# A two-layer decoder on 8 cores: cross attention laid out in two strips of 64 rows, linear values computed by pairs of chunks, part of each normalisation on ScalarE, and a new order of all calls

## The chip, the cores and the metric

The kernel runs as one program on the 8 cores of a Trainium2 chip. Each core works alone: there is no communication between cores. The metric is the device time in microseconds of the slowest core, as the median of several runs.

## The reference, cut to what matters

A decoder of two layers with pre-normalisation works on x of shape (2, 512, 128). Each layer adds a self attention, a cross attention to a context of 77 tokens, and a feed-forward part:

```
x = x + L0_attn(norm(x))          # 16 heads of 8, 4 key heads, window of 32, rotary
x = x + L0_xattn(norm(x), ctx)    # 16 heads of 8, 77 keys
x = x + L0_ffn(norm(x))           # 128 -> 512 -> 128, gelu
x = x + L1_attn(norm(x))          # linear attention, causal, gated, normalised output
x = x + L1_xattn(norm(x), ctx, mask)
x = x + L1_ffn(norm(x))           # 8 experts, the best one chosen by reconstruction loss
# cross attention:
q = (q_in @ Wq + bq).reshape(bs, q_len, h, d).transpose(0, 2, 1, 3)
k = (k_in @ Wk + bk).reshape(bs, k_len, h, d).transpose(0, 2, 1, 3)
score = jnp.einsum('bhqd,bhkd->bhqk', q, k) / jnp.sqrt(jnp.float32(d))
attn = jax.nn.softmax(jnp.where(mask, -1e30, score), axis=-1)
out = jnp.einsum('bhqk,bhkd->bhqd', attn, v)
```

Four cores share one batch row. Each of them computes nearly the whole chain for all 512 tokens, and only the last part for its own 128 tokens.

## The kernel before, in words

The 512 tokens are two halves of 256, called b = 0 and 1 (two "chunks" of 128 tokens in each, index c). Everything is done once for each half, and the two halves are interleaved so that the engines overlap. Each half has four PSUM banks of its own. All synchronisation is by semaphores written by hand, and the order of the work on each engine is a list of calls written out by hand at the end of each engine's function; an engine executes its list strictly in order.

TensorE's list also has calls `keep_warm(bank, n)` (L1191): n matrix products of zeros with 512 columns that give no result and fill time in which TensorE would otherwise wait.

**Normalisation** (`norm_stats`, `rsqrt_ln`, `normalise`). VectorE takes the statistics of both chunks, ScalarE computes 1/sqrt by a logarithm and an exponential, VectorE applies it to both chunks (L739), TensorE transposes (L1198), ScalarE copies the transposed half out (L429). There are seven such places: LN_ATT0, LN_X0, LN_F0, LN_ATT1, LN_GATE, LN_X1, LN_F1.

**Cross attention.** The 16 heads are four groups g of four. `cross_setup` on VectorE builds `k_stack` (L848): for each group, a block of 128 rows by 4 x 77 columns in which rows 0 to 95 hold three copies of the group's 32 key rows (two high parts and a low part of a split of fp32 into two fp32r numbers), each kept only in the columns of its own head, and rows 96 to 99 hold -1 for the shift. Queries are stacked likewise in `q_stack`, with four projections to each half (`cross_project`, L1204). For each group:

- ScalarE rounds the projected queries (L482), and VectorE writes the low part into rows 32 to 63 (L857).
- `maxima_scores` (L1369): one product of 128 rows and 308 columns for each chunk and group; `cross_maxima` (L865) takes the largest score of each head on VectorE. That is 8 products and 8 reductions to a half.
- `transpose_shift` turns the maxima; `copy_shift` writes four rows for each group into `q_stack`, two groups on ScalarE (L488) and two on VectorE (L871).
- `cross_scores` (L1391): 308 key columns are taken in three parts r; in each, four products of 256 tokens, two to a bank. ScalarE takes the exponential of two at a time (`cross_probs`, L494), six to a half. `cross_sums` (L1412) and `cross_values` (L1400) follow, then `cross_output` (L1208).

**Linear attention** (layer 1). `linear_values(b, n)` is called for each of four chunks of 64 tokens: one product with the running state (L1493, all 128 rows), then 16 small products (L1497, 64 rows by 32 columns of the array, 64 tokens). Even chunks lie on rows 0 to 63, odd ones on rows 64 to 127, and they go to different banks. GpSimd copies `v_heads` (L382) and adds up the states (L396).

Constants come in packs by DMA. `route_table` is six small operations on VectorE that only the last stage needs.

## Time and profile before

| | |
|---|---|
| median of 3 runs | 140.16 us (140.06 to 140.24) |
| the profiled execution | 139.86 us |
| its span on the slowest core (4) | 137.9 us (136.7 to 137.9 over the cores) |
| TensorE products, busy | 131.8 us, 96% of the span |
| VectorE busy | 88.3 us, 64% |
| ScalarE busy | 78.1 us, 57% |
| GpSimd busy | 15.7 us, 11% |
| granted TensorE clock | 1.000 on seven cores, 0.994 on core 1 |
| DMA | 6.00 MB, nearly all in the first eighth of the span |

The span runs from the first to the last instruction of a core; 1.96 us lie around it. A busy TensorE includes the products of zeros. Products are pipelined, so their durations overlap; the pace of a run of them is better read from the chain, where a piece ends when the next begins.

### The profile page before, as it was taken

The page shows a single profiled execution, that of the slowest core. Times are in us where ns is not written, and L with a number is a line of the kernel's source. Part 1 is how long each engine was busy: PE and PEld are TensorE (multiplying, and loading weights), DVE is VectorE, ACT ScalarE, POOL GpSimd, SP SyncE. Part 2 cuts the span into 40 slices and gives each one's busy share as a digit, 9 for nine tenths or more (in the row PEclk, how much of TensorE's full clock was granted, in tenths as well). Part 3 has the DMA queues.
Part 4 walks back from the last instruction along what each step waited for, and adds up shares of the span by engine and source line. Part 5 has one row for each costly group of instructions (what it writes and reads, how often), then busy time and mean ns, then how long its engine had stood idle before and what let it go on. Part 6 is the DMA issues. An engine that isn't in the chain of part 4 may idle for free.

```text
span 137.9 us, 3432 instructions; the slowest of 8 cores (136.7 to 137.9 us)
## 1 busy us (share of the span) xinstructions
PE 131.8 (96%) x1377; PEld 89.5 (65%) x1377; DVE 88.3 (64%) x263; ACT 78.1 (57%) x180; POOL 15.7 (11%) x47
## 2 busy tenths in 40 slices
PE   5999999999999899999999999999999999999990
PEld 2376768768665665669896854885565755559790
DVE  0619999586489994516697869647599963343240
ACT  3136059087552968796979693013574979633250
POOL 7400000000204200020200446000220000000000
PEclk9999999999999999999999999999999999999999
DMA  4999992000000000000000000000000000000000
GB/s 111 154 294 302 370 328 104 7 5 0 2 0 5 0 0 0 5 0 0 0 5 2 0 0 5 0 5 5 0 0 0 0 5 0 0 0 0 5 2 21
DMA packets 2372, 6.00 MB, mean 44 GB/s; under 512 B 411, under 2 KB 948, under 8 KB 2228
## 3 DMA queue, kind: packets, MB, share of 16 engines
q1 hardware_dynamic: 2356, 5.78, 14.0%
q8 instruction: 11, 0.18, 0.5%
q14 instruction: 5, 0.04, 0.1%
HBM read 5.71 MB, written 0.07 MB: 42 GB/s over the span
## 4 chain that ended last, share of the span: by engine, by line
PE 78%; DVE 13%; ACT 4%; issue 2%; POOL 0%; DVEq 0%; ACTq 0%; POOLq 0%
PE bank L1191 12%; PE bank L1204 8%; PE bank L1391 5%; PE bank L1412 4%; PE bank L1400 4%; DVE shift L865 4%; PE bank L1497 3%; PE bank L1369 3%; PE bank L1263 3%; PE bank L1208 3%; DVE q_stack L857 3%; PE bank L1579 3%; PE bank L1278 3%; PE bank L1198 2%; PE bank L1493 2%
## 5 line engine op out<-in xcount | busy, mean ns | idle before, releaser
L1191 PE MATMUL bank<-zeros 128*128 128x512 bf16 x81 | 24.7, 415 | 1.4 <-POOL zeros L339 1.4
L1191 PEld LDWEIGHTS bank<-zeros 128*128 128x128 bf16 x81 | 8.2, 108 | 9.5 <-issue 4.0
L865 DVE TENSOR_REDUCE shift<-bank 128x4 f32<-128x308 f32 x32 | 13.0, 469 | 0.3
L416 ACT ACTIVATE lnv<-mv,eps 128x2 f32<-128x2 f32 x14 | 4.1, 294 | 15.6 <-DVE mv L735 15.6
L368 POOL TENSOR_TENSOR X<-X,rows 128x256 f32<-128x256 f32 x6 | 4.4, 730 | 70.6 <-DVE xn L739 70.6
L1369 PE MATMUL bank<-k_stack,q_stack 128*128 128x308 f32 x32 | 10.7, 379 | 0.4 <-DVE q_stack L857 0.4
L1391 PE MATMUL bank<-q_stack,k_stack 100*103 100x256 f32 (+1 forms) x48 | 10.6, 316 | 0.5 <-DVE q_stack L871 0.3
L482 ACT ACTIVATE q_stack<-bank,pack_b 128x256 fp32r<-128x256 f32 x16 | 7.3, 474 | 5.4 <-PE bank L1204 5.4
L739 DVE TENSOR_SCALAR xn<-X,mv,rstd 128x128 f32<-128x128 f32 x20 | 6.0, 342 | 6.3 <-ACT rstd L419 6.3
L1391 PEld LDWEIGHTS bank<-q_stack,k_stack 100*103 100x103 f32 (+1 forms) x48 | 6.8, 168 | 3.5 <-ACT probs L494 1.2
L1369 PEld LDWEIGHTS bank<-k_stack,q_stack 128*128 128x128 f32 x32 | 5.8, 189 | 4.6 <-DVE q_stack L857 3.1
L732 DVE BATCH_NORM_STATS2 stats<-X 128x6 f32<-128x128 f32 x24 | 5.8, 284 | 4.3 <-DMA X<-in_x 4.0
L1204 PE MATMUL bank<-xnT_row,pack_b 128*128 128x256 f32 x32 | 8.5, 382 | 0.0
L744 DVE TENSOR_TENSOR X<-X,bank 128x256 f32<-128x256 f32 x10 | 4.2, 420 | 6.5 <-PE bank L1208 5.7
L494 ACT ACTIVATE probs<-bank,mask_col 103x512 f32<-103x512 f32 (+1 forms) x12 | 7.8, 684 | 0.8 <-PE bank L1391 0.6
L494 ACT ACTIVATE probs<-bank 103x512 f32<-103x512 f32 (+1 forms) x12 | 6.6, 593 | 1.7 <-PE bank L1391 1.7
L857 DVE SCALAR_TENSOR_TENSOR q_stack<-bank,pack_b,q_stack 32x256 fp32r<-32x256 f32 x16 | 7.2, 474 | 0.6 <-ACT q_stack L482 0.3
L429 ACT ACTIVATE xnT_row<-bank 128x256 f32<-128x256 f32 x10 | 3.9, 386 | 5.8 <-PE bank L1198 5.8
L1400 PE MATMUL bank<-probs,vx 103*32 103x256 f32 (+1 forms) x96 | 7.0, 384 | 0.0
L1412 PE MATMUL bank<-probs,pack_b 103*32 103x256 f32 (+1 forms) x96 | 6.6, 385 | 0.0
L797 DVE TENSOR_REDUCE shift_b<-bank 128x8 bf16<-128x512 f32 x8 | 5.0, 682 | 1.9 <-PE bank L1263 1.9
L1204 PEld LDWEIGHTS bank<-xnT_row,pack_b 128*128 128x128 f32 x32 | 5.5, 190 | 0.7 <-issue 0.4
(205 smaller groups left out, 270.8 us busy)
## 6 DMA issues: line engine op xcount, KB each, us to landing
pack_e<-in_pack_e SPq DMA_DIRECT2D x1, 1038.5 KB, 14.0
pack_b<-in_pack_b SPq DMA_DIRECT2D x1, 756.5 KB, 11.0
pack_b<-in_pack_b SPq DMA_DIRECT2D x1, 516.0 KB, 9.5
pack_c<-in_pack_c SPq DMA_DIRECT2D x1, 514.0 KB, 8.8
pack_d<-in_pack_d SPq DMA_DIRECT2D x1, 481.0 KB, 10.8
pack_a<-in_pack_a SPq DMA_DIRECT2D x1, 453.5 KB, 7.5
pack_a<-in_pack_a SPq DMA_DIRECT2D x1, 336.0 KB, 6.1
pack_m<-in_pack_m SPq DMA_DIRECT2D x1, 328.0 KB, 8.3
```

The costliest lines, as they stand in the source:

```text
L482: act.activation(q_stack[b][:, g, :], bank[b][g][:, 0:T], ACT.Identity, bias=w("b", f"bq{l}")[:, g:g + 1]).then_inc(q_high[b], 1)
L494: act.activation(probs[b][0:hi - lo, 2 * p:2 * p + 2, :], halves(bank[b][1 + p % 2])[0:hi - lo], ACT.Exp, bias=mask_col[0:hi - lo, p // 2: ...
L732: dve.bn_stats(stats[b][:, c, :], norm_source(b, ln)[:, c, :]).then_inc(stats_done[b], 1)
L739: dve.tensor_scalar(norm_target(b, ln, c), norm_source(b, ln)[:, c, :], mv[b][:, c, 0:1], rstd[b][:, c:c + 1], ALU.subtract, ALU.mult).the ...
L857: dve.scalar_tensor_tensor(q_stack[b][low, g, :], bank[b][g][low, 0:T], w("b", f"bq{l}")[low, g:g + 1], q_stack[b][low, g, :].bitcast(F32) ...
L865: dve.tensor_reduce(shift[b][:, c, g, 0:GH], bank[b][g][:, 0:GK].rearrange("p (h k) -> p h k", k=S2), AX.X, ALU.max).then_inc(xa_max[b], 1)
L1191: pe.matmul(target[:, :], zeros[:, 0:P], zeros[:, :], start=True, stop=True)
L1204: return pe.matmul(target, weights, xnT[b][:, NOW], start=True, stop=True)
L1369: pe.matmul(bank[b][g][:, 0:GK], q_stack[b][:, g, tok(c)], k_stack[l][:, g, :, :], start=True, stop=True).then_inc(xa_ps[b], 1)
L1391: mm = pe.matmul(halves(bank[b][1 + p % 2])[0:hi - lo, n, :], k_stack[l][0:STACK, g, :, :].rearrange("p h s -> p (h s)")[:, lo:hi], q_stac ...
L1400: mm = pe.matmul(bank[b][3][WIN * g:WIN * (g + 1), 0:T], vx[l][0:hi - lo, r, g, :], probs[b][0:hi - lo, NG * r + g, :], start=(r == 0), st ...
L1412: mm = pe.matmul(bank[b][0][WIN * g:WIN * (g + 1), 0:T], w("b", "same_head")[0:hi - lo, WIN * r:WIN * (r + 1)], probs[b][0:hi - lo, NG * r ...
```

## The change

**Cross attention in two strips.** Two groups of heads now share one block: group p lies on rows 0 to 63 (the upper strip) and group p + 2 on rows 64 to 127 (the lower one), for p = 0 and 1. Instead of one block of 128 rows there are two keys (`k_high`, `k_low`) and two queries (`q_both`, `q_shift`), whose products are added up in PSUM. A projection now serves two groups, so there are two to a half instead of four. The maxima take two products for each strip, and a reduction covers two banks at once; in layer 1 the mask is added by two more products of bf16. The scores take two products for each group, strips together only in the first part r = 0. The shift is copied once by each of two engines, 16 rows of 512 elements. The exponentials of layer 1 have no bias any more. `k_high` and `k_low` are built on GpSimd (`stack_keys`), not on VectorE.

**Linear values by pairs.** `linear_values(b, m)` does an even and an odd chunk together: first the products with the states, then the small products alternately.

**Normalisation.** VectorE applies chunk 0 and computes `minus_mean`; ScalarE applies chunk 1 (not at LN_GATE).

**Order.** All four lists are rewritten. `keep_warm` products go from 81 to 106. `route_table` goes to the end of VectorE's list. `stack_keys(1)` stands ahead of the copies of `v_heads` and the state sums on GpSimd. TensorE's list can be cut into eight stretches by calls that both versions have:

| stretch, from the first call of one to the first call of the next | keep_warm products before | after |
|---|---|---|
| A: start | 25 | 24 |
| B: `window_scores(1)` | 17 | 23 |
| C: `cross_scores(0, 0, 0, ...)` | 2 | 1 |
| D: `ffn_hidden(0, 0)` | 16 | 24 |
| E: `linear_values(0, 0)` | 15 | 19 |
| F: `cross_project(0, 1, 0)` | 0 | 11 |
| G: `cross_scores(0, 1, 0, ...)` | 3 | 0 |
| H: `transpose_xn(0, LN_F1, 0)` to the end | 3 | 4 |

In stretch A the first transposes stand behind 19 such products instead of 17.

```diff
+            def stack_keys(l):
+                pool.wait_ge(pack_in["b"], 16)
+                pool.wait_ge(k_built[l], 3)
+                pool.tensor_tensor(k_high[l][:, :, :, :],
+                                   kx_high[l][:, :, :].bitcast(F32).unsqueeze(2).broadcast_to([P, NP, GH, S2]),
+                                   w("b", "high_of").unsqueeze(1).unsqueeze(3).broadcast_to([P, NP, GH, S2]), ALU.mult
+                                   ).then_inc(k_built[l], 1)
+                if l:
+                    pool.wait_ge(mask_set, 5)
+                pool.tensor_tensor(k_low[l][:, :, :, :],
+                                   kx_low[l][:, :, :].bitcast(F32).unsqueeze(2).broadcast_to([P, NP, GH, S2]),
+                                   w("b", "low_of").rearrange("p (n h) -> p n h", n=NP).unsqueeze(3)
+                                   .broadcast_to([P, NP, GH, S2]), ALU.mult).then_inc(k_built[l], 1)
...
+            def normalise(b, ln):
+                act.wait_ge(stats_done[b], STATS * (ln + 1))
+                act.activation(norm_target(b, ln, 1), norm_source(b, ln)[:, 1, :], ACT.Identity, bias=minus_mean[b][:, 0:1],
+                               scale=rstd[b][:, 1:2]).then_inc(xn_done[b], 1)
...
+            def cross_queries(b, l, p):
+
+                act.wait_ge(xq_ps[b], NP * l + p + 1)
+                act.activation(q_shift[b][:, p, :], bank[b][p][:, 0:T], ACT.Identity, bias=w("b", f"bq_low{l}")[:, p:p + 1],
+                               scale=w("b", "low_row")).then_inc(q_high[b], 1)
+
+            def copy_shift(b, l):
+
+                act.wait_ge(xa_ps[b], XA_PS * (l + 1))
+                act.activation(q_shift[b][0:SHIFTS, :, :], bank[b][0][0:SHIFTS, 0:T].unsqueeze(1).broadcast_to([SHIFTS, NP, T]),
+                               ACT.Copy).then_inc(sT_done[b], 1)
...
-                act.activation(probs[b][0:hi - lo, 2 * p:2 * p + 2, :], halves(bank[b][1 + p % 2])[0:hi - lo], ACT.Exp,
-                               bias=mask_col[0:hi - lo, p // 2:p // 2 + 1] if l else 0.0).then_inc(xexp_done[b], 1)
+                act.activation(probs[b][0:hi - lo, 2 * p:2 * p + 2, :], halves(bank[b][1 + p % 2])[0:hi - lo], ACT.Exp
+                               ).then_inc(xexp_done[b], 1)
...
+                dve.scalar_tensor_tensor(minus_mean[b][:, :], mv[b][:, 1, 0:1], -1.0, rstd[b][:, 1:2], ALU.mult, ALU.mult
+                                         ).then_inc(stats_done[b], 1)
...
+                dve.tensor_reduce(shift[b][:, c, :, 8 * p + 1:8 * p + 1 + GH],
+                                  two_banks[b][p][:, :, 0:GK].rearrange("p s (h k) -> p s h k", k=S2), AX.X, ALU.max
+                                  ).then_inc(xa_max[b], 1)
...
+            def maxima_scores(b, l, c, p):
                 if c:
-                    pe.wait_ge(xa_max[b], NG * (NC * l + c - 1) + g + 1)
+                    pe.wait_ge(xa_max[b], NP * (NC * l + c - 1) + p + 1)
                 else:
-                    pe.wait_ge(q_low[b], NG * l + g + 1)
-                pe.matmul(bank[b][g][:, 0:GK], q_stack[b][:, g, tok(c)], k_stack[l][:, g, :, :],
-                          start=True, stop=True).then_inc(xa_ps[b], 1)
+                    pe.wait_ge(q_low[b], NP * l + p + 1)
+                if l:
+                    pe.wait_ge(mask_set, 5)
+                    pe.wait_ge(ones_set, 2)
+                    for s in range(2):
+                        pe.matmul(bank[b][2 * s + p][:, 0:GK], ones_b[strip(s), :],
+                                  mask_b[strip(s), :, :].rearrange("p h k -> p (h k)"), start=True, stop=False,
+                                  skip_group_check=True)
+                for s in range(2):
+                    pe.matmul(bank[b][2 * s + p][:, 0:GK], q_both[b][strip(s), p, tok(c)],
+                              k_high[l][strip(s), p, :, :].rearrange("p h k -> p (h k)"), start=not l, stop=False,
+                              skip_group_check=True)
+                for s in range(2):
+                    pe.matmul(bank[b][2 * s + p][:, 0:GK], q_shift[b][strip(s), p, tok(c)],
+                              k_low[l][strip(s), p, :, :].rearrange("p h k -> p (h k)"), start=False, stop=True,
+                              skip_group_check=True).then_inc(xa_ps[b], 1)
...
+            def cross_scores(b, l, r, strips):
...
+                for p in range(NP):
+                    for k, q in ((k_high, q_both), (k_low, q_shift)):
+                        for s in strips:
+                            mm = pe.matmul(halves(bank[b][1 + s])[0:hi - lo, p, :],
+                                           k[l][strip(s), p, :, :].rearrange("p h k -> p (h k)")[:, lo:hi],
+                                           q[b][strip(s), p, :], start=k is k_high, stop=k is k_low, skip_group_check=True)
+                            if p == NP - 1 and k is k_low:
+                                mm.then_inc(xs_ps[b], 1)
...
+            def linear_values(b, m):
...
+                pair = (2 * m, 2 * m + 1)
+                for n in pair:
+                    before = (b, n - 1) if n else (b - 1, NCH - 1)
+                    if before[0] >= 0:
+                        if state_count(*before):
+                            pe.wait_ge(state_sum[before[0]], state_count(*before))
+                        pe.matmul(bank[b][2 + n % 2][:, q_block(m, CH)], state[before[0]][:, before[1], :], qT[b][:, q_block(n, CH)],
+                                  start=True, stop=True)
                 for i in range(4):
                     for g in range(4):
                         h = 4 * g + i
+                        for n in pair:
+                            r = slice(CH * (n % 2), CH * (n % 2) + CH)
+                            mm = pe.matmul(bank[b][2 + n % 2][WIN * g:WIN * (g + 1), q_block(m, CH)], v_heads[b][r, m, h, :],
+                                           causal_p[b][r, m, CH * h:CH * (h + 1)],
+                                           start=((b, n) == (0, 0) and i == 0), stop=(i == 3), skip_group_check=True)
+                            if m == NC - 1 and i == 3 and g == 3:
+                                mm.then_inc((even_ps, pv_ps)[n % 2][b], 1)
...
+            cross_setup(0)
+            cross_setup_values(0)
             normalise_heads(1)
-            cross_setup_values(0)
-            cross_setup(0)
...
             cross_setup_values(1)
-            cross_setup(1)
+            padding_mask()
             add_ffn(1)
             norm_stats(1, LN_ATT1)
+            normalise(1, LN_ATT1)
+            cross_setup(1)
             gram_weights()
-            normalise(1, LN_ATT1, 0)
-            normalise(1, LN_ATT1, 1)
             rotate_both(0)
```

## Rows read from the trace of the kernel before

**Rows 1.** The page: the chain that ended last, by engine.

```profile
PE 78%; DVE 13%; ACT 4%; issue 2%; POOL 0%; DVEq 0%; ACTq 0%; POOLq 0%
```

**Rows 2.** The chain in order of time, core 4: start us, us, what.

```profile
1.39 6.16 PE bank L1191 x17
7.76 0.65 PE bank L1191 x3
...
25.04 1.94 PE bank L1263 x64
...
33.85 1.12 PE bank L1287 x64
...
37.22 0.86 PE bank L1204 x4
...
48.43 0.24 PE bank L1391 x2
...
60.22 1.92 PE bank L1204 x8
...
69.86 1.31 DVE k_stack L848 x2
...
85.84 0.58 PE bank L1497 x32
86.42 0.36 PE bank L1493 x2
...
99.41 1.88 PE bank L1204 x8
...
108.77 0.29 PE bank L1369 x2
...
119.91 0.37 PE bank L1198 x2
```

**Rows 3.** The timeline, core 4: start us, us, engine, line, operation, count.

```profile
27.00 2.48 DVE L797 TENSOR_REDUCE shift_b<-bank 128x8 bf16<-128x512 f32 x4 [1.71 <-PE bank L1263]
34.84 0.60 DVE L739 TENSOR_SCALAR xn<-X,mv,rstd 128x128 f32<-128x128 f32 x2 [0.60 <-ACT rstd L419]
38.20 0.91 DVE L857 SCALAR_TENSOR_TENSOR q_stack<-bank,pack_b,q_stack 32x256 fp32r<-32x256 f32 x2 [0.31 <-ACT q_stack L482]
43.05 2.40 DVE L865 TENSOR_REDUCE shift<-bank 128x4 f32<-128x308 f32 x6
46.65 0.85 PE L1391 MATMUL bank<-q_stack,k_stack 100*102 100x256 f32 x3
107.06 1.03 PE L1391 MATMUL bank<-q_stack,k_stack 100*102 100x256 f32 x4
```

**Rows 4.** Groups by form: busy us, mean ns, idle before.

```profile
L482 ACT ACTIVATE q_stack<-bank,pack_b 128x256 fp32r<-128x256 f32 x16 | 7.3, 474 | 5.4 <-PE bank L1204 5.4
L368 POOL TENSOR_TENSOR X<-X,rows 128x256 f32<-128x256 f32 x6 | 4.4, 730 | 70.6 <-DVE xn L739 70.6
L396 POOL TENSOR_TENSOR state<-state 128x128 f32<-128x128 f32 x6 | 2.7, 455 | 0.9 <-DVE state L906 0.6
L533 ACT ACTIVATE oT<-bank,pack_d 128x256 f32<-128x256 f32 x2 | 1.1, 563 | 3.0 <-PE bank L1198 3.0
L567 ACT ACTIVATE mid<-mid,chosen 128x128 f32<-128x128 f32 x2 | 0.7, 394 | 0.5 <-DVE chosen L1007 0.5
```

**Rows 5.** The timeline, core 4: GpSimd's copies beside a VectorE operation.

```profile
77.69 1.78 POOL L382 COPY win_exp<-v_tok 128x64 f32<-128x64 f32 x4 [11.47 <-DVE v_tok L898]
77.82 0.69 DVE L891 TENSOR_TENSOR by_cos<-probs,pack_a 128x512 f32<-128x512 f32 x1 [0.28 <-ACT probs L511]
...
81.30 0.77 POOL L382 COPY win_exp<-v_tok 128x64 f32<-128x64 f32 x4 [1.83 <-DVE v_tok L898]
```

**Rows 6.** The timeline, core 6, first normalisation beside GpSimd's fills.

```profile
4.63 0.81 DVE L739 TENSOR_SCALAR xn<-X,mv,rstd 128x128 f32<-128x128 f32 x2 [0.66 <-ACT rstd L419]
4.65 0.57 POOL L361 MEMSET shift<- 128x256 f32 x2
```

588 lines of the change are left out of this document (244 added, 344 removed).

## The prediction

> **What bounds the kernel now.** I read the page first, then the chain by engine, the chain in order of time, and for each stretch between two TensorE calls the timeline. The chain by engine [rows 1] gives TensorE 78% and VectorE 13%: TensorE's list sets the end, and where it waits it waits mostly for VectorE. Part of TensorE's time is products of zeros, 0.215 us each at full clock (0.65 for 3) [rows 2]. They cost nothing only while the call behind them would have waited anyway, so the change has to be costed by stretch: TensorE's instructions and fillers on one side, the wait that ends each stretch on the other. The borders on the chain are A 0 to 25.04, B to 46.65, C to 60.22, D to 85.84, E to 99.41, F to 107.06, G to 119.91, H to the end [rows 2, 3].
>
> **The prices.** On TensorE: a projection 0.43 (0.86 for 2), a maxima product of 308 columns 0.145 (0.29 for 2), a score product 0.12 (0.24 for 2), sixteen small linear products 0.58, one state product between them 0.36 [rows 2]. On VectorE: a query operation 0.455, a reduction 0.40 at 308 columns (2.40 for 6) and 0.62 at 512 (2.48 for 4), hence 0.73 at 616 by the same slope; two normalisations 0.60 [rows 3]. No row shows two strips of 64 rows in fp32r at the same time. The nearest is the window values, 32 products alternating between rows 0 to 63 and 64 to 127 with 128 columns: 1.12 us [rows 2], where sixteen linear products with half the columns, all on one side, take 0.58. Four times the column work in 1.9 times the time says that the two sides run side by side. So I take a pair of strips for the price of one (0.145 and 0.12); the other bound is twice that.
>
> **A, -0.3 us.** The first transposes wait for the fillers: the 17 end at 7.55, and two more push them back 0.43. Key projections go from four to two (-0.33) and there is one filler less overall (-0.2). `cross_setup(0)` and its values now stand ahead of `normalise_heads(1)` and take about 1.9 us of VectorE's time there. That pushes TensorE's masks of half 1 to about 22.4, which still leaves `window_scores(1)` at 24.7 instead of 25.04.
>
> **B, -1.0.** VectorE sets this stretch, from the first query operation at 38.20 to the shift. Ahead of the shift of half 0 it loses two of four query operations (-0.91) and trades eight reductions for four (3.20 against 2.92, -0.28); `minus_mean` for one normalisation gives -0.15. Against that, ScalarE has its normalisation between `rsqrt_ln` and the copies of the window outputs, and these delay VectorE's first query by about 0.25; the shift copy has 512 elements instead of 256, +0.1. Sum -1.0. The 6 fillers more (1.3 us) lie in the time that two projections fewer to each half (-1.72) leave.
>
> **C, 0.** TensorE sets it. Score products before: 24 in line. After: 4 slots for r = 0 and 8 for each of the other parts, since `UPPER` and `LOWER` are called one behind the other; 20 slots to a half, 40 in all, so +16 x 0.107 = +1.7 (256 columns at the pace of 512 in 0.215). One filler less, -0.2. Before, its own instructions sum to about 11.4 of 13.6 us, the rest being waits for the last shift copies (VectorE's half of them came a microsecond after the first scores), for maxima and for exponentials. After, 13.2 of instructions and about 0.4 of waits. The gain in waits pays for the products.
>
> **D, +0.5.** Eight fillers more, +1.7; keys and the mask product -0.55. The two `k_stack` operations that stood on the chain (1.31 [rows 2]) leave VectorE, so `add_ffn(1)` comes as soon as the products are there, but ScalarE's inserted normalisations sit between its table loads and silu; net of waits -0.65.
>
> **E, -1.5.** Linear values: before 8 x 0.58 + 7 x 0.36 = 7.2. After four pairs at 0.58 and states at 0.36 + 3 x 0.57 = 2.1, together 4.4: -2.8. Four fillers more, +0.85. Instructions now sum to about 11.4, and 0.6 to 0.7 of waits remain for VectorE's gate, which comes only when both chunks are done: 12.05 against 13.57.
>
> **F, -0.75.** As B: -0.91, -0.28, -0.15; +0.15 for the mask products ahead of the first maxima, +0.1 for the copy, +0.35 because `normalise(1, LN_X1)` now stands behind both query operations. The 11 fillers (2.4 us) fit into the stretch: with them its instructions sum to 6.2 of 6.9 us.
>
> **G, +0.85.** As C, +1.7 of scores, and +0.6 for the mask products of half 1 (4 x 0.145), -0.65 for three fillers, and waits that fall only from 1.3 to 0.5 us. **H, +0.2:** one filler more in a stretch that is full to the end.
>
> ScalarE's normalisation itself: it has a bias and a scale per row. A copy with a scale of 128 elements takes 0.39, and bias and scale together cost 0.09 more than a bias alone (563 against 474 ns) [rows 4], so about 0.45, behind `minus_mean`. From 1/sqrt to both chunks that is 0.65, where VectorE takes 0.64 now. I cost it at nothing on the chain; the bounds are -0.1 and +0.1 for each of six places.
>
> Sum: -0.3 - 1.0 + 0 + 0.5 - 1.5 - 0.75 + 0.85 + 0.2 = -2.0.
>
> **GpSimd.** `stack_keys` is the part that this sum leaves out. A two-input operation takes 455 ns for 128 elements and 730 for 256 [rows 4], so 616 elements take about 1.5 us, and there are two for each layer: 3.0 us. Nothing waits for them (layer 0: ready near 25, wanted near 36; layer 1: ready near 76, and the `v_heads` copies queued behind are wanted at 85). But they read SBUF beside VectorE. [Rows 5] show the two disturbing each other: four copies on GpSimd take 0.77 us alone and 1.78 beside VectorE's sums with two SBUF inputs, while VectorE's own operation keeps its 0.69. [Rows 6] show the reverse: two normalisations take 0.81 instead of 0.60 beside GpSimd's fills. In layer 0 the operations on GpSimd would start at about 21.4, just ahead of `normalise_heads(1)`; in layer 1 at about 73.2, just ahead of `gram_weights` and `rotate_both(0)`. Since a reading operation of GpSimd gave way in [rows 5], I take as likeliest that VectorE loses about one operation's length, 1.5 us, in layer 1, less 0.6 of slack before silu of half 1, and nothing in layer 0: +0.9. The bounds are 0 and 3.6.
>
> The Trainium skill (SBUF — State Buffer, "Who interferes with whom" and "SBUF: two separate sides") states that GpSimd and a VectorE operation with two SBUF inputs, or in a two-port mode, take a shared port pair as an exclusive lock, and the one that comes second is blocked for the whole instruction. The trace agrees for GpSimd as the second. By that rule VectorE pays in both layers, and the first rival below is what comes out.
>
> **Forecast.** Profiled execution 137.9 - 2.0 + 0.9 = 136.8 us of span, with 1.96 around it 138.8; the median of the runs stands 0.3 above the profiled one, so 139.1. I say 139.0. Its own range is 138.3 to 139.8.
>
> **Rivals.**
> - *GpSimd holds VectorE up in both layers (slower).* At 22.4 the first operation of `normalise_heads(1)` finds GpSimd reading until 22.9, then the second product takes the port until 24.8; the query heads are done at 26.4 instead of 24.4, and `window_scores(1)` starts at 26.4, 1.6 later than in the sum. In layer 1 `gram_weights` is cut in two, `rotate_both(0)` starts near 76.9 instead of 74.3, 2.0 after slack. Sum -2.0 + 3.6 = +1.6: 141.8, or 141.0 where VectorE gets in between. It decides from a delay of 2 us in all. For it: [rows 5, 6]. Against: in [rows 5] VectorE lost nothing. Chance 0.22.
> - *GpSimd costs nothing.* -2.0: 138.1. Chance 0.25.
> - *Fillers and waits.* TensorE's fillers grow by 5.3 us, its other work falls by 2.8 (projections -3.4, linear -2.8, keys and mask product -0.9, scores +3.4, masks +1.0). The total can fall only if waits fall by 4.5 us. If only half of that comes, +2.2 on the forecast: 140.3 to 141.3. Chance 0.13.
> - *The strips don't run side by side.* Scores of r = 0 +1.7, maxima behind the first scores +2.3, linear values +2.3: 143 or more. Against it: the window values [rows 2]. Chance 0.06.
>
> The forecast has 0.34. A change within 0.2% (0.3 us) is about what a measurement of this kernel can't tell from none. Faster: 0.33 of the forecast, 0.25, and 0.02 of the fillers' case: 0.60. Slower: 0.21 + 0.09 + 0.06 = 0.36; 0.04 between. The range from 137.0 to 141.8 leaves out the strips' case, the top of the first rival and the bottom of the second.
>
> **What would show it.** Score pieces for one strip on the chain: 0.45 to 0.5 for four products, 0.5 for eight in r = 0. Reductions at 0.73. Pairs of linear values at 0.6 for 64 records. GpSimd's two products near 21.4 and 73.2 at 1.5 us each, and whether `normalise_heads(1)`, the scaling inside `gram_weights` and `rotate_both(0)` are longer than 0.42, 0.22 and 0.69. First scores near 45.3 and 104, plus the delay. The forecast is wrong if these stalls are long, or if fillers end later than what they cover.

## The result: slower by 0.9%

The changed kernel takes 141.37 us (median of 6 runs, 141.01 to 142.0) where the kernel before took 140.12 beside it (140.01 to 140.3). The ratio is 1.0089, with a 95% interval of 1.0063 to 1.0115: 1.25 us slower. Forecast was 139.0, faster. All medians here are of executions in which neither die as a whole showed a lower granted clock. The profiled execution took 141.02, with a span of 139.2 us. TensorE still sets the end, and more so than in [rows 1]. From the page of the changed kernel, its busy times and its chain by engine:

```profile
PE 132.1 (95%) x1470; PEld 88.4 (63%) x1470; DVE 80.8 (58%) x237; ACT 78.5 (56%) x177; POOL 21.4 (15%) x56
...
PE 84%; DVE 11%; issue 2%; POOL 0%; ACT 0%; DVEq 0%; POOLq 0%
...
L897 DVE TENSOR_REDUCE shift<-bank 128x8 f32<-128x616 f32 x16 | 12.2, 795 | 1.9 <-PE bank L1363 1.9
```

GpSimd has no share in the chain, yet without its part the rest of the change comes out faster than the kernel before (experiment 3). Its part has to be looked for in VectorE's rows, in their durations. The timeline of the changed kernel, layer 0, core 7 (start, duration, engine):

```profile
21.81 1.22 POOL L396 TENSOR_TENSOR k_high<-kx_high,pack_b 128x616 fp32r<-128x616 f32 x1 [15.81 <-DVE kx_low L880]
...
22.56 0.75 DVE L827 TENSOR_TENSOR kT_row<-by_cos,rms 128x256 f32<-128x256 f32 x1
...
22.99 1.40 POOL L402 TENSOR_TENSOR k_low<-kx_low,pack_b 128x616 fp32r<-128x616 f32 x1
...
23.23 2.63 DVE L830 SCALAR_TENSOR_TENSOR q_win<-by_cos,gain_group,rms 128x256 f32<-128x256 f32 x4
...
26.01 2.01 PE L1255 MATMUL bank<-kT_row,q_win 32*128 32x64 f32 x64 [0.67 <-DVE q_win L830]
```

`kT_row` takes 0.42 undisturbed and the four `q_win` 1.67; here they take 0.75 and 2.63, so `normalise_heads(1)` loses 1.29 us, and on this core `window_scores(1)` starts at 26.01, not at 24.7 as forecast. The second product takes 1.40 and not 1.22: `kT_row` was there first, and there it was GpSimd that gave way. The same in layer 1, ahead of the rotations:

```profile
75.70 1.22 POOL L396 TENSOR_TENSOR k_high<-kx_high,pack_b 128x616 fp32r<-128x616 f32 x1 [7.77 <-DVE kx_low L880]
75.80 1.21 DVE L974 TENSOR_SCALAR gram_w<-pack_e 128x128 f32<-128x128 f32 x1
...
76.88 1.22 POOL L402 TENSOR_TENSOR k_low<-kx_low,pack_b 128x616 fp32r<-128x616 f32 x1
...
77.18 0.28 DVE L972 TENSOR_TENSOR gram_w<-bank,pack_e 128x128 f32<-128x128 f32 x1
...
77.38 0.80 DVE L974 TENSOR_SCALAR gram_w<-pack_e 128x128 f32<-128x128 f32 x1
...
78.43 0.68 DVE L925 TENSOR_TENSOR by_cos<-probs,pack_a 128x512 f32<-128x512 f32 x1
...
80.66 0.41 PE L1449 MATMUL bank<-ident,kT_row 128*128 128x128 f32 x2 [1.01 <-DVE kT_row L928]
```

Both scalings of `gram_weights` (0.22 each undisturbed) end 0.1 us after a product of GpSimd ends; between them the product with one input in PSUM takes its usual 0.28 beside GpSimd. They lose 1.57 us, `rotate_both(0)` starts at 78.43, and TensorE waits 1.01 for the keys.

Lengths of the stretches, each the median over the eight cores, in us. The column "both late" is the third experiment below and "best" the ninth; "forecast" is the change forecast without GpSimd's part.

| stretch | before | changed | both late | best | forecast | changed, less before |
|---|---|---|---|---|---|---|
| A | 24.49 | 25.52 | 24.85 | 23.84 | -0.3 | +1.03 |
| B | 21.68 | 21.12 | 21.12 | 21.04 | -1.0 | -0.56 |
| C | 13.50 | 13.90 | 13.91 | 13.91 | 0 | +0.40 |
| D | 25.62 | 27.42 | 26.31 | 25.74 | +0.5 | +1.80 |
| E | 13.56 | 13.22 | 13.12 | 13.04 | -1.5 | -0.34 |
| F | 7.72 | 7.19 | 7.19 | 7.19 | -0.75 | -0.53 |
| G | 12.79 | 12.86 | 12.87 | 12.79 | +0.85 | +0.07 |
| H | 17.78 | 17.44 | 17.44 | 17.44 | +0.2 | -0.34 |

A differs by up to 1.6 us between cores of one execution, and the cause is the pace of the first zero products: they start 0.43 us apart and go over to 0.215 (TensorE's two clock levels), and in the changed kernel that comes at 4.4 us on core 1 and at 7.3 on core 2. In the microsecond from 5 to 6 the one works through six of them, the other through three. The first transposes follow the last of these products on every core. From the first transposes to the end of A all cores of a kernel agree within 0.1 us, so prices in A are better read there:

| | before | changed | both late | experiment 6 | experiment 7 | best | experiment 11 |
|---|---|---|---|---|---|---|---|
| first transposes at, median | 6.91 | 7.40 | 7.47 | 7.30 | 6.92 | 6.59 | 7.95 |
| from there to the end of A | 17.59 | 18.12 | 17.38 | 17.26 | 17.38 | 17.26 | 18.24 |

The other stretches repeat within 0.1 us, but for H in the kernel before (17.69 to 18.10) and for E, of which more below.

### The profile page after: what moved, and what is told of

Its sections match the earlier page's. It is cut to its first block, busy times and chain, and to the rows that moved or that the text cites. A ratio compares the mean times of both kernels' runs of the same rounds, so it can differ in the third digit from the quotient of the medians.

```text
span 139.2 us, 3596 instructions; the slowest of 8 cores (137.3 to 139.2 us)
## 1 busy us (share of the span) xinstructions
PE 132.1 (95%) x1470; PEld 88.4 (63%) x1470; DVE 80.8 (58%) x237; ACT 78.5 (56%) x177; POOL 21.4 (15%) x56
## 4 chain that ended last, share of the span: by engine, by line
PE 84%; DVE 11%; issue 2%; POOL 0%; ACT 0%; DVEq 0%; POOLq 0%
PE bank L1183 18%; PE bank L1196 8%; PE bank L1387 6%; PE bank L1397 4%; PE bank L1409 4%; PE bank L1200 3%; PE bank L1190 3%; PE bank L1255 3%; PE bank L1425 3%; PE bank L1578 3%; PE bank L1359 2%; PE bank L1498 2%; DVE q_win L830 2%; PE bank L1363 2%; PE bank L1279 2%
## 5 line engine op out<-in xcount | busy, mean ns | idle before, releaser
L1183 PE MATMUL bank<-zeros 128*128 128x512 bf16 x106 | 30.4, 407 | 1.4 <-POOL zeros L355 1.4
L1183 PEld LDWEIGHTS bank<-zeros 128*128 128x128 bf16 x106 | 10.5, 103 | 12.2 <-issue 4.6
L535 ACT ACTIVATE probs<-bank 103x512 f32<-103x512 f32 (+1 forms) x24 | 13.0, 593 | 5.7 <-PE bank L1387 5.7
L897 DVE TENSOR_REDUCE shift<-bank 128x8 f32<-128x616 f32 x16 | 12.2, 795 | 1.9 <-PE bank L1363 1.9
L1387 PE MATMUL bank<-q_both,k_high 64*103 64x256 f32 (+1 forms) x48 | 8.9, 315 | 0.0
L1387 PE MATMUL bank<-q_shift,k_low 64*103 64x256 f32 (+1 forms) x48 | 8.1, 276 | 0.0
L1387 PEld LDWEIGHTS bank<-q_both,k_high 64*103 64x103 f32 (+1 forms) x48 | 5.5, 163 | 3.4 <-ACT q_shift L529 1.7
L1359 PE MATMUL bank<-k_high,q_both 64*128 64x308 f32 x32 | 7.0, 393 | 0.1
L523 ACT ACTIVATE q_shift<-bank,pack_b 128x256 fp32r<-128x256 f32 x8 | 4.4, 557 | 4.8 <-PE bank L1196 4.8
L947 DVE TENSOR_TENSOR win_probs<-bank,pack_d 128x512 f32<-128x512 f32 x8 | 5.1, 684 | 1.4 <-PE bank L1474 1.4
L460 ACT ACTIVATE xn<-X,minus_mean,rstd 128x128 f32<-128x128 f32 x10 | 4.9, 491 | 1.7 <-DVE minus_mean L774 1.7
```

Of the source, the lines that this page charges most:

```text
L460: act.activation(norm_target(b, ln, 1), norm_source(b, ln)[:, 1, :], ACT.Identity, bias=minus_mean[b][:, 0:1], scale=rstd[b][:, 1:2]).then ...
L535: act.activation(probs[b][0:hi - lo, 2 * p:2 * p + 2, :], halves(bank[b][1 + p % 2])[0:hi - lo], ACT.Exp).then_inc(xexp_done[b], 1)
L897: dve.tensor_reduce(shift[b][:, c, :, 8 * p + 1:8 * p + 1 + GH], two_banks[b][p][:, :, 0:GK].rearrange("p s (h k) -> p s h k", k=S2), AX.X ...
L947: dve.tensor_tensor(causal_p[b][:, :, REP * CH * g:REP * CH * (g + 1)] .rearrange("p j (i q) -> p j i q", i=REP), bank[b][g][:, :].rearran ...
L1183: pe.matmul(target[:, :], zeros[:, 0:P], zeros[:, :], start=True, stop=True)
L1359: pe.matmul(bank[b][2 * s + p][:, 0:GK], q_both[b][strip(s), p, tok(c)], k_high[l][strip(s), p, :, :].rearrange("p h k -> p (h k)"), start ...
```

## Experiments

Each ran beside the kernel before, on the same chip. A ratio is to the kernel before, with its 95% interval. A difference between two of the kernels is one of their medians, some of them from two chips; the kernel before stood at 139.99 to 140.16 beside all of them.

**1 to 3. When GpSimd builds the stacks.** One, then the other, then both builds are moved to a later time, on the same engine. In the third both edits stand together:

```
+            pool.wait_ge(q_done[1], REP)
             stack_keys(0)
...
             add_bias(1, LN_F0)
-            stack_keys(1)
...
                     pool.tensor_tensor(state[b][:, n, :], ...
+            stack_keys(1)
             pool.wait_ge(bv_added, 1)
```

Layer 0 late. 

> The changed kernel, with GpSimd's two products of layer 0 held back until the last query head of half 1 is written; all else as it is. Theory 'GpSimd's lock': the products then run near 25 to 27.5 beside TensorE's window work and VectorE's next reductions; the key head takes 0.42 again instead of 0.75, the four query heads 1.67 instead of 2.63, window_scores(1) starts near 24.9 instead of 26.0 and the stretch to it shrinks by 0.9 to 1.1 us. Of that the whole kernel keeps most: 140.4 (ratio to the changed kernel's 141.37 of 0.993). Rival 'order and fillers': the four start fillers and the calls moved ahead of the heads are what makes this stretch long; then window_scores(1) stays at 25.7 or later and the time at 141.2 to 141.5.

Layer 1 late. 

> The changed kernel, with GpSimd's two products of layer 1 placed behind the state sums (wanted only at the projections of layer 1, near 99). Theory 'GpSimd's lock': gram_weights falls by 1.5 us (the two scalings of 1.21 and 0.80 back to 0.22), rotate_both(0) starts near 76.9 instead of 78.4, the stretch between ffn_hidden(0,0) and linear_values(0,0) shrinks by 1.2 to 1.6, and the time is 140.0 (139.8 to 140.3) if the products disturb nobody in their new place; up to 0.5 more if they lengthen VectorE's masks of the linear products. Rival 'order and fillers': this stretch is set by TensorE's own calls and fillers, and the time stays at 141.1 to 141.5.

Both late. 

> Both moves together. Theory 'GpSimd's lock': the sum of the two, 139.0 (138.7 to 139.5), faster than the kernel before by 0.7 to 1.4 us, since every other part of the change then stands without its price. Rival 'order and fillers': 141.0 or more; in between (140.0 to 140.6) if a delay in layer 0 is taken up by waits in the second stretch, which VectorE sets anyway.

Measured: 140.60 us (1.0029, 1.0015 to 1.0044), 140.32 (1.0014, 0.9997 to 1.0031) and 139.42 (0.9953, 0.9939 to 0.9967). Against the changed kernel's 141.37 that is -0.77, -1.05 and -1.95: the two prices add up, and without them the rest of the change is faster than the kernel before. The first two came out 0.2 to 0.3 above what was expected, the third inside its range. Behind the first transposes A loses 0.74 us of its length, and D 1.11, which is 1.85 of the 1.95. The timeline of the third, core 3:

```profile
22.38 0.42 DVE L828 TENSOR_TENSOR kT_row<-by_cos,rms 128x256 f32<-128x256 f32 x1
22.72 1.67 DVE L831 SCALAR_TENSOR_TENSOR q_win<-by_cos,gain_group,rms 128x256 f32<-128x256 f32 x4
...
24.47 1.22 POOL L396 TENSOR_TENSOR k_high<-kx_high,pack_b 128x616 fp32r<-128x616 f32 x1 [18.55 <-DVE q_win L831]
...
25.09 2.01 PE L1256 MATMUL bank<-kT_row,q_win 32*128 32x64 f32 x64
...
74.91 0.22 DVE L975 TENSOR_SCALAR gram_w<-pack_e 128x128 f32<-128x128 f32 x1
...
75.97 0.68 DVE L926 TENSOR_TENSOR by_cos<-probs,pack_a 128x512 f32<-128x512 f32 x1
...
86.32 1.89 DVE L948 TENSOR_TENSOR win_probs<-bank,pack_d 128x512 f32<-128x512 f32 x3 [0.29 <-PE bank L1475]
86.39 1.22 POOL L396 TENSOR_TENSOR k_high<-kx_high,pack_b 128x616 fp32r<-128x616 f32 x1
```

The same products on the same engine, but VectorE's rows have their undisturbed durations again. In layer 0 the heads are done at 24.39 and TensorE comes to `window_scores(1)` at 25.09: the loss of 1.29 first uses up such slack, which is why A keeps only 0.74 of it. In layer 1 GpSimd now works while VectorE reads one operand from PSUM (`win_probs`): each of the three takes its usual 0.68, and the product 1.22.

**4. The collision alone, in the kernel before.** Four products of 616 elements on GpSimd that nobody reads, at the same two places:

```
+            pool.wait_ge(win_max[0], KVH)
+            extra_products(0)
...
+            pool.wait_ge(stats_done[1], 2 * NC * (LN_ATT1 + 1))
+            extra_products(1)
```

> The kernel before, with four products of 616 elements added on GpSimd that nobody reads: two released by the last window maxima of half 0, just ahead of normalise_heads(1), and two by the last mean and variance of half 1 ahead of layer 1's attention, just ahead of gram_weights. Theory 'GpSimd's lock': VectorE's operations with two SBUF inputs wait for whole products: normalise_heads(1) 1.0 to 1.3 longer, gram_weights 1.5 longer, the time 140.1 + 2.0 = 142.1 (141.3 to 142.9). Rival: the stretches have slack and the order of the change costs the time; then the kernel stays at 140.0 to 140.5.

Measured: 149.94 us (1.0695, 1.0677 to 1.0712), far more than expected. Seven cores of the profiled execution have spans of 139.8 to 141.1, with A 2.2 (1.9 of it behind the first transposes) and D 1.0 longer than before: about 3 in all, more than the 2.0 expected, by the mechanism expected. The eighth has 148.2. Core 5's timeline shows the price, core 4's what the eighth pays on top:

```profile
19.72 2.73 POOL L378 TENSOR_TENSOR extra<-ctxT,pack_b 128x616 f32<-128x616 f32 x2 [14.43 <-DVE shift_b L815]
...
19.92 3.60 DVE L808 SCALAR_TENSOR_TENSOR q_win<-by_cos,gain_group,rms 128x256 f32<-128x256 f32 x4
```

```profile
26.54 1.02 PE L1270 MATMUL bank<-pack_m 128*128 128x512 bf16 x4 [1.95 <-DVE rows L861]
...
27.49 3.48 PE L1281 MATMUL bank<-kT_row,q_win 32*128 32x64 f32 x64
```

The four query heads take 3.60 instead of 1.67, and the 1.93 is what A loses. On core 4 TensorE waited 1.95 us for VectorE, and by the table of stretches of time below (third to last column: granted clock) it worked at 0.50 afterwards, its 1.2 GHz level, in 28 to 34; the window scores took 3.48 instead of 2.0.

```profile
24.00:26.00 2.00, 0.59 (x3) 0.09 (x1) 1.97 (x6) 0.82 (x2) 0.00 (x0) 1.00 0.01 4
...
28.00:30.00 2.00, 2.00 (x44) 2.00 (x43) 0.00 (x0) 0.00 (x0) 0.00 (x0) 0.50 0.00 0
```

That makes B 2.9 us longer on this core. The clock fell a second time, from 96.0 to 106.3, and E is 4.1 longer. No wait stands ahead of this second fall: TensorE is in the middle of `linear_values`, whose sixteen products then take 1.08 us instead of 0.65:

```profile
97.96 1.08 PE L1515 MATMUL bank<-win_probs,win_exp 64*32 64x64 f32 x32
```

So the collision's own price is shown, about 3 us here. The rest of the 9.8 came on the one core whose clock fell twice, which neither theory had. The first fall came behind the longer wait; whether the second has to do with it is not shown.

**5. What the pairs are worth.** With both builds late, `linear_values` goes through one chunk after the other again:

```
-                for i in range(4):
-                    for g in range(4):
-                        h = 4 * g + i
-                        for n in pair:
+                for n in (2 * m, 2 * m + 1):
...
+                    for i in range(4):
+                        for g in range(4):
```

> The kernel with both of GpSimd's builds late (139.42 us), with linear_values going through one chunk after the other again, as in the kernel before, all else as it is. It asks what the pairs are worth: forecast 2.8 us, while the trace shows 0.79 to 0.85 us for a pair's 64 records where 0.58 was forecast, and 0.4 to 1.0 us without work in the middle of linear_values(1,1). Theory 'a pair costs 1.4 chunks and TensorE then runs into its instruction fetch': sixteen products take 0.58 again, the stall goes, and the stretch E grows by only 0.3 to 0.9 us: 139.7 to 140.3. Rival 'the pairs bring what was forecast and other waits ate it': then E grows by 2 us or more: 141.4. Rival 'the pairs bring nothing': 139.3 to 139.5.

Measured: 141.39 us (1.0088, 1.0073 to 1.0103), 1.97 more than with pairs. But that is two things. On cores 0, 2 and 4 the clock stays at full and E takes 14.07, against 13.1 with pairs; on the other five it takes 15.4. Core 6's stretches of time:

```profile
92.00:94.00 2.00, 2.00 (x91) 1.68 (x83) 0.93 (x5) 0.50 (x2) 0.00 (x0) 1.00 0.00 0
94.00:96.00 2.00, 2.00 (x61) 1.45 (x51) 0.58 (x2) 0.09 (x1) 0.00 (x0) 0.84 0.04 8
96.00:98.00 2.00, 2.00 (x9) 1.60 (x8) 0.76 (x5) 0.53 (x2) 0.00 (x0) 0.50 0.00 0
```

TensorE shows no wait there, and the clock falls all the same. At full clock the pairs are worth 0.95 us beside the typical core with pairs (13.12), and 1.9 beside a core with pairs that doesn't stop in E (12.2, experiment 10). The measured time is the one that the rival named (141.4), but of the 2.3 us that E grows on five cores 1.3 is the clock, which no theory had. The first theory's growth of E (0.3 to 0.9) is nearly that of the three cores at full clock, and as it said they don't stop in `linear_values`.

**6. Where the normalisation stands.** With both builds late, VectorE normalises both chunks again, without `minus_mean`:

```
-                act.activation(norm_target(b, ln, 1), ..., ACT.Identity, bias=minus_mean[b][:, 0:1],
-                               scale=rstd[b][:, 1:2]).then_inc(xn_done[b], 1)
...
-                if ln == LN_GATE:
+                if True:
                     dve.tensor_scalar(norm_target(b, ln, 1), ...
```

> The kernel with both builds late (139.42), with both chunks of every layer norm normalised on VectorE again, and no minus_mean. The forecast had ScalarE's part at nothing, within 0.1 each way for six places. The trace shows 0.17 for minus_mean and 0.49 for ScalarE's normalisation where VectorE takes 0.30 for a second one. Theory 'worth nothing': 139.2 to 139.6. Rival 'ScalarE's normalisation is late and delays six transposes by 0.1 to 0.2 each': 138.6 to 138.9. Rival 'it relieves VectorE where it sets the end (cross stretches)': 139.8 to 140.3.

Measured: 138.69 us (0.9903, 0.988 to 0.9927), -0.73, the time of the second theory. D falls by 0.57, A behind the first transposes by 0.12; the cross stretches hardly move (B -0.09, G -0.08). So it is one long delay and not six short ones. The 0.49 of the operation is not the loss; what is queued ahead of it is. In the changed kernel, core 7, ahead of `transpose_xn(1, LN_ATT1)`:

```profile
74.06 0.20 ACT L456 ACTIVATE rstd<-lnv 128x2 f32<-128x2 f32 x1
74.28 1.28 ACT L448 ACT_TABLE_LOAD   x1
...
75.58 0.60 ACT L552 ACTIVATE probs<-bank 128x512 f32<-128x512 f32 x1
...
76.07 0.48 ACT L460 ACTIVATE xn<-X,minus_mean,rstd 128x128 f32<-128x128 f32 x1
...
76.61 0.44 PE L1190 MATMUL bank<-ident,xn 128*128 128x128 f32 x2
```

and in this kernel, core 3:

```profile
73.05 0.20 ACT L457 ACTIVATE rstd<-lnv 128x2 f32<-128x2 f32 x1
...
73.55 0.34 DVE L761 TENSOR_SCALAR xn<-X,mv,rstd 128x128 f32<-128x128 f32 x1
...
75.33 0.38 PE L1172 MATMUL bank<-ident,xn 128*128 128x128 f32 x2
```

From the start of `rstd` to the end of the second chunk it is 2.49 us with ScalarE, which loads the table of silu and computes the first silu in between, and 0.84 with VectorE.

**7 and 8. Zero products.** With both builds late, four fewer ahead of the first transposes, and, in another kernel, the eight of D left out that the change adds:

```
-            keep_warm(bank[1][3], 11)
+            keep_warm(bank[1][3], 7)
             transpose_xn(0, LN_ATT0, 0)
```

```
-            keep_warm(bank[1][3], 7)
+            keep_warm(bank[1][3], 3)
             transpose_xn(1, LN_ATT1, 0)
...
-            keep_warm(bank[1][1], 7)
+            keep_warm(bank[1][1], 3)
             linear_products(1)
```

The start. 

> The kernel with both builds late (139.42), with four zero products fewer ahead of the first transposes (7 instead of 11, 15 in all; the kernel before had 17). Theory 'the start fillers end later than what they cover': the first transposes come up to 0.9 us earlier, as far as x and its normalisation are there, and the kernel gains 0.2 to 0.6: 138.8 to 139.2. Rival 'x and the normalisation set the first transposes': 139.3 to 139.5. Rival 'the clock': with fewer products at the start the granted clock rises later and the kernel is slower, 139.8 or more.

Stretch D. 

> The kernel with both builds late (139.42), with the eight zero products that the change adds to the stretch from ffn_hidden(0,0) to linear_values(0,0) left out (four ahead of transpose_xn(1,LN_ATT1), four ahead of linear_products(1)). Theory 'TensorE's list sets this stretch, fillers included': up to 1.7 us less, 137.7 to 138.6. Rival 'VectorE sets it (rotations, causal masks) and the fillers lie in its waits': 139.2 to 139.6. Rival 'the clock': the granted clock falls in the longer waits, as it fell on one core of the kernel before with products added, and the kernel is slower by 1 us or more.

Measured: 138.72 us (0.9901, 0.9888 to 0.9914), -0.70; the first transposes come 0.55 earlier, and behind them nothing changes; and 139.50 (0.9957, 0.9941 to 0.9972), no difference, D -0.16. At the start the products were what the transposes waited for. In the changed kernel, core 7, the normalised chunks are there at 5.38 and the transposes start at 7.89:

```profile
1.39 6.66 PE L1183 MATMUL bank<-zeros 128*128 128x512 bf16 x19 [1.39 <-POOL zeros L355]
...
4.89 0.49 ACT L460 ACTIVATE xn<-X,minus_mean,rstd 128x128 f32<-128x128 f32 x1 [0.23 <-DVE minus_mean L774]
...
7.89 0.38 PE L1190 MATMUL bank<-ident,xn 128*128 128x128 f32 x2
```

Four products at 0.215 are 0.86. In D eight of them are worth 0.16 in the stretch and nothing in the time, so they lie almost wholly in waits, and eight fewer cost no clock either.

**9. Both gains together.** Experiments 6 and 7 in one kernel, both builds late. 

> The kernel with both builds late (139.42), with VectorE normalising both chunks (alone worth -0.73) and four start products fewer (alone worth -0.70). If the two gains are independent, 138.0 (137.8 to 138.2). If both only move the same first transposes, where each gave its share of stretch A (-0.33 and -0.55), 138.3 to 138.6.

Measured: 137.96 us (0.9841, 0.9822 to 0.986). The two gains add up (-0.73 and -0.70, together -1.46), and this kernel beats both: 2.2 us less than the kernel before, 3.4 less than the changed one.

**10 and 12. The time without work in `linear_values(1, 1)`.** In the changed kernel TensorE stops in the middle of a call that waits for nobody. Core 7 first; core 1, in the same execution, doesn't stop:

```profile
94.24 0.34 PE L1498 MATMUL bank<-win_probs,win_exp 64*32 64x64 f32 x16
95.34 0.71 PE L1498 MATMUL bank<-win_probs,win_exp 64*32 64x64 f32 x48 [0.76 <-issue]
```

```profile
93.27 0.86 PE L1498 MATMUL bank<-win_probs,win_exp 64*32 64x64 f32 x64
```

It is tied to a place in TensorE's list, not to data: with four zero products fewer ahead of it the rest behind the stop has 44 records and not 48, with eight fewer 40 (experiments 7, core 5, and 8, core 3):

```profile
93.20 0.68 PE L1499 MATMUL bank<-win_probs,win_exp 64*32 64x64 f32 x44 [0.42 <-issue]
```

```profile
93.62 0.65 PE L1499 MATMUL bank<-win_probs,win_exp 64*32 64x64 f32 x40 [0.97 <-issue]
```

The DMA records show instruction packets: 16 KB on one queue, which keep pace with TensorE's list, and 8 KB on another. That the latter belong to the other engines was the guess; the experiments bear it out for one packet of GpSimd's and one of VectorE's. The two experiments, both on top of experiment 9, lengthen these engines' lists in places where their engines are idle, to move their packets away from TensorE's:

```
+            for _ in range(16):
+                pool.wait_ge(ones_set, 2)
...
+            for _ in range(24):
+                dve.wait_ge(zeros_set, 1)
```

GpSimd's alone. 

> The same kernel as the one above it in this call, with 16 waits on a count long reached added to GpSimd's list ahead of its copies of the value heads, where it idles for some 10 us. It asks what the 0.4 to 1.0 us without work in linear_values(1,1) are. Theory 'two instruction fetches in a row': TensorE's list of 16 KB is fetched late where an 8 KB packet of another engine goes out just ahead of it (in all cores of all runs with the stall, and in none without), and that packet is GpSimd's. Longer lists move its border to an earlier time: the 8 KB packet near 89.7 moves ahead of 86, the stall goes on all eight cores, stretch E shrinks by 0.4 to 0.7 and the time by as much: 137.4 to 137.8 if the other is at 138.0. Rival 'the packet belongs to VectorE or ScalarE': it stays, and nothing changes. Rival 'TensorE's fetch alone is too slow for pairs': the packet moves and the stall stays.

VectorE's too. 

> The kernel with GpSimd's list lengthened (138.15; its 8 KB packet went from 84 to 81, another one near 88 stayed and came just ahead of TensorE's on four of eight cores, which are the four with the stall), with 24 waits on a count long reached added at the start of VectorE's list, where it waits some microseconds for x. Theory 'two instruction fetches in a row, and the second is VectorE's': the packet near 88 moves to 80 to 85, the stall goes on all eight cores, the stretch E is 12.4 to 12.6 on all of them (12.71 in the median before, up to 13.3 on the cores with the stall), and the time, which the slowest core sets, falls to 137.4 to 137.8. Rival 'it is ScalarE's': nothing changes, 138.0 to 138.3. Rival 'the packet moves but the stall stays': then the order of the packets is not its cause.

Measured: 138.0 us (0.9838, 0.9815 to 0.986) and 137.85 (0.9838, 0.9804 to 0.9873): by the time no different from experiment 9. The traces say more. GpSimd's longer list moved one packet from 84 to 81; the one near 88 stayed, so it was not GpSimd's. VectorE's longer list moved that one to between 82.5 and 83.9. Four cores of eight stopped in each, seven in experiment 9. Bytes of all queues in 40 slices from 82 to 92 in experiment 10, core 7, which stops, and core 5, which doesn't (66 is a packet of 16 KB, 33 one of 8 KB):

```profile
GB/s 0 0 0 0 0 66 0 0 0 0 0 0 0 0 0 0 0 0 0 0 0 0 0 33 66 0 0 0 0 0 0 0 0 0 0 0 0 0 0 66
```

```profile
GB/s 0 0 0 0 0 66 0 0 0 0 0 0 0 0 0 0 0 0 0 66 0 0 0 33 0 0 0 0 0 0 0 0 0 66 0 0 0 0 0 0
```

TensorE's second packet comes 4.8 us after its first on the one, and 3.4 on the other. Over the changed kernel and its ten variants with pairs, 88 cores: 68 stop, and on all of them these two packets are 4.3 to 5.3 us apart; on the 20 that don't, 3.3 to 3.7. On 62 of the 68 an 8 KB packet goes out less than a microsecond ahead of the late one, on none of the 20. But in experiment 12 four cores stopped with no such packet there. E has a median of 12.2 us on cores that don't stop and 13.3 on those that do. What makes the packet late stays open, and so does whether the late packet is what stops TensorE, though the two never come apart. The neighbour's packet near it was not the cause: taking it away did not end the stops.

Another neighbour is a lead that was not followed. In eight of these kernels GpSimd's 8 KB packet goes out just ahead of TensorE's *first* packet of the two, and 58 of 64 cores stop. In experiments 10, 11 and 12 it does not, and 10 of 24 stop (4, 2 and 4). That is one profiled execution of each kernel.

**11. The same work on VectorE.** In the changed kernel VectorE makes the two products of each layer itself, behind `cross_setup`, in place of GpSimd:

```
             cross_setup_values(0)
+            stack_keys(0)
             normalise_heads(1)
...
             cross_setup(1)
+            stack_keys(1)
             gram_weights()
```

> The changed kernel (141.37), with the two products of each layer's key stacks made by VectorE itself in the same place, right behind cross_setup, and none by GpSimd. The kernel before paid VectorE 1.5 us for its own two products of the same size. Theory 'where they stand is all GpSimd's engine saves nothing there': VectorE waits about as long for GpSimd as it would work itself, so the time is 141.2 to 141.7. Rival 'the lock costs more than the work': 140.6 or less. Rival 'GpSimd did save part of it': 142.0 or more, as each layer's stretch grows by another 0.3 or more.

Measured: 141.90 us (1.0105, 1.0077 to 1.0134), between the two expectations: 0.5 more than the changed kernel, with overlapping intervals. The median of A is 0.66 longer, but 0.55 of that is the pace of the zero products at the start; behind the first transposes A is 0.12 longer, and D is 0.10 shorter. The timeline of core 6:

```profile
23.08 0.79 DVE L875 TENSOR_TENSOR k_high<-kx_high,pack_b 128x616 fp32r<-128x616 f32 x1
23.78 0.80 DVE L881 TENSOR_TENSOR k_low<-kx_low,pack_b 128x616 fp32r<-128x616 f32 x1
24.83 1.67 DVE L814 SCALAR_TENSOR_TENSOR q_win<-by_cos,gain_group,rms 128x256 f32<-128x256 f32 x4
```

VectorE needs 0.79 and 0.80 for the products where GpSimd needs 1.22 and 1.40, and its heads have their undisturbed 1.67 again. So in both layers it made next to no difference whether VectorE did this work itself or stood waiting for it.

## Why the prediction was wrong

**The step that failed: the term for GpSimd, +0.9, which measured 1.95.** The forecast put the collision at nothing in layer 0 and at 0.9 in layer 1. Moving the builds gives 0.77 and 1.05 us, and 1.95 together. The error was in the reading of [rows 5]: VectorE keeps its 0.69 beside GpSimd's copies there, and from that it was taken that GpSimd's reading operation gives way. That row shows only who came second. In both places of the change GpSimd came first, and VectorE's operations with SBUF operands stood until its product ended.

The Trainium skill (SBUF — State Buffer, "SBUF: two separate sides") states that GpSimd and a VectorE operation in a two-port mode, or with two SBUF inputs beside a GpSimd operation that reads SBUF, take one port pair as an exclusive lock: the one that starts first has it for its whole instruction, and the other blocks. The trace of the changed kernel agrees in both layers: 1.21, 0.75 and 2.63 for VectorE's operations that came second, 1.40 for the GpSimd product that did, and the usual 0.28 for the operation with one input in PSUM.

The first rival described this rightly, with its mechanism and its rows. Its price of 3.6 was too high, since VectorE got in between the two products, and part of what it lost was hidden (1.29 lost in A and 0.74 kept, 1.57 and 1.11 in D). That its range, 141.0 to 141.8, holds the measured time is luck: the price was 1.6 too high and the rest of the sum 1.3 too low.

**With that price right the forecast would have been 140, no change.** -2.0 + 1.95 is about zero, and the measured +1.25 needs 1.3 more. The same 1.3 stands between the forecast without GpSimd (-2.0) and the kernel with both builds late (-0.7). By the table of stretches it is a balance: E came out 1.1 us longer than forecast, A 0.7, B and C 0.4 each, D and F 0.2 each; G came out 0.8 and H 0.5 shorter. The third rival (only half of the waits fall) named this kind of miss, with 2.2. Three parts of it were measured:

- *ScalarE's normalisation, costed at nothing with bounds of 0.1 for each place:* 0.73 (experiment 6), most of it in D (0.57). The duration was nearly right (0.49 against 0.45). What was left out is the queue: a table load of 1.28 and a silu of 0.60 in D, a square of 0.60 in A, stand between `rstd` and it. The forecast had named the table loads in D, for silu's sake, and not asked what they do to the normalisation behind them.
- *Stretch A:* the two added start products were costed at +0.43, and the first transposes come 0.49 later. The -0.3 for the whole of A therefore asked for -0.7 behind them, and with both builds late -0.21 is what there is. That the products of the start are price and not cover holds for the older ones too (0.70 for four), but two of those four the kernel before had as well: that gain is no miss of this term.
- *The stop in TensorE's list, in E,* which no step of the forecast had: 1.1 us on the cores that stop.

The kernel of experiment 9 takes 138.0, and the forecast's sum without GpSimd gives 138.1. That is a coincidence: experiment 9 takes back a part of the change and two older start products, and the sum has errors that cancel.

**Stretch by stretch.** B: about half of the forecast gain (-0.56). A reduction of 616 elements takes 0.795 and not 0.73, which is 0.26 for the four ahead of the shift; the rest of the miss was not tested. F: -0.53 of -0.75, with the same four reductions. C: +0.4 instead of 0; the gain in waits was smaller than the added products, and of the working's own terms 11.4, +1.7 and -0.2 make 12.9, not the 13.2 that it goes on with. G: +0.07 instead of +0.85. There the score products cost less than forecast: `UPPER` and `LOWER` called one behind the other overlap as `BOTH` does where both exponentials are done. The timeline of the changed kernel, core 7, in G:

```profile
112.14 0.38 PE L1387 MATMUL bank<-q_both,k_high 64*103 64x256 f32 x2
112.25 0.39 PE L1387 MATMUL bank<-q_shift,k_low 64*103 64x256 f32 x2
112.37 0.38 PE L1387 MATMUL bank<-q_both,k_high 64*103 64x256 f32 x2
112.49 0.39 PE L1387 MATMUL bank<-q_shift,k_low 64*103 64x256 f32 x2
112.80 0.64 PE L1409 MATMUL bank<-probs,pack_b 102*32 102x256 f32 x8
```

Eight products of both strips in 0.65 us, where the forecast had 8 x 0.12. So the strips do run side by side, as taken from the window values of [rows 2], and the fourth rival is out. H came out at -0.34, 0.5 better than forecast; nothing here tested why.

**E: -0.34 of -1.5.** A pair of linear values takes 0.79 to 0.86 and not 0.58, so the pairs themselves bring less. Other parts of the stretch were put too high by nearly as much, for on the cores that don't stop E is 12.2, where the forecast had 12.05; which parts was not tested. The rest is the stop in TensorE's list, 1.1 us on six cores of the eight.

**D: +1.80.** With both late +0.69, with VectorE normalising +0.12: the forecast's +0.5 lies between. Eight fillers at 1.7 us were put into that sum; experiment 8 gives 0.16 for them. They were cover and not price, so that the sum came near was luck: gains of about as much did not come.

## What to carry to other kernels

An engine that has no share in the chain can still be the cause: look at the durations of the same operation with and without its neighbour at work, and move the neighbour's work to where the other reads PSUM or has nothing to do before moving it to another engine; the same products on the same engine cost 1.95 us less at another time, while giving them to VectorE in the old place gained nothing. An operation that kept its time beside a neighbour may only have come first. Price an operation that changes engine from the moment its input is there to its end, with everything queued ahead of it on the new engine, table loads above all, not by its own duration. Fillers have to be told apart one group at a time: four at the start were worth 0.7 us, eight in D nothing.

## What the runs showed of the hardware

- GpSimd's product of 616 elements holds VectorE's scaling with a single SBUF input (0.22) as well as its products with two (0.42): they last until GpSimd's ends, 0.75 to 1.21. The other way round, GpSimd's product behind a VectorE operation takes 1.40 instead of 1.22. VectorE's products with one input in PSUM pass beside it (0.28).
- TensorE can stop in a call that waits for nothing. On 68 of 88 cores it stopped for 0.4 to 1.0 us in a stretch of dense small products (136 matrix products and their weight loads, 2.8 us where it doesn't stop), at a fixed place in its list, and on these cores alone one instruction packet of 16 KB was sent 4.3 to 5.3 us after the one before instead of 3.3 to 3.7. E is 1.1 us longer with it. That the list had run dry fits these rows; no experiment shows it. The Trainium skill (Runtime: NRT & Kernel Launch, "Instruction fetch mechanics") states blocks of 16 KiB, 256 instructions, fetched by the sequencer's own queue while the current block runs, the cost mostly hidden. The trace agrees on the size of TensorE's packets; the other queue's are 8 KB, and if the stop is the fetch, its cost isn't hidden here.
- Behind a wait of 1.95 us the granted clock of one core fell from 1.00 to 0.50, which cost 2.9 us. On the same core it fell again in `linear_values`, at 4.1 us, and in experiment 5 it fell there on five cores of eight: each time TensorE showed no wait at all, and the sixteen-product calls went one side at a time. That order alone is not enough: the kernel before has it too, and kept 1.00 there on all eight cores.
- At the start zero products are 0.43 us apart and then 0.215, and the change came at 4.4 us on one core and 7.3 on another of one execution. Where products of the start are on the path, this spread goes straight into the time of the core.
